# Quantised attention with int8 rounding, heads in 32-row quadrants, and two heads per instruction

**Profiler page.** The page is one execution under the profiler, slowest core; times in us unless marked ns, Lnnn a source line. Parts: engine busy times, 40 slices in busy tenths (PEclk is TensorE's granted clock), DMA queues, the critical chain, the costliest instruction groups (busy, mean ns, idle before and its releaser), DMA issues.

```text
span 1592.8 us, 24448 instructions
## 1 busy us (share of the span) xinstructions
PE 1320.8 (83%) x7332; PEld 850.3 (53%) x7414; DVE 1052.8 (66%) x2935; ACT 827.8 (52%) x1670; POOL 626.2 (39%) x1103
## 2 busy tenths in 40 slices
PE   4888899898776687999848888998986766779997
PEld 1333567643444465777624445776434444557775
DVE  4556444456898866888745553444569978678886
ACT  1344344434887654666414442344358977555664
POOL 3123121102787634544421231212037876435443
PEclk8567899999999787999956678999989997979999
DMA  6000000000000010111000000000000000101110
GB/s 253 1 1 1 1 1 0 1 0 1 2 2 2 1 50 18 41 47 49 22 22 1 1 1 0 1 1 1 0 1 2 2 1 8 47 14 51 43 42 28
DMA packets 16786, 30.23 MB, mean 19 GB/s; under 512 B 1465, under 2 KB 7047, under 8 KB 16263
## 3 DMA queue, kind: packets, MB, share of 16 engines
q1 hardware_dynamic: 16647, 28.57, 5.6%
HBM read 27.52 MB, written 1.05 MB: 18 GB/s over the span
## 4 chain that ended last, share of the span: by engine, by line
PE 32%; POOL 6%; DVE 5%; issue 4%; ACT 3%; POOLq 0%; DVEq 0%; ACTq 0%
POOL shared_bd L1585 3%; PE low_banks L913 2%; PE bank L754 2%; PE low_banks L915 2%; PE low_banks L914 2%; PE low_banks L771 2%; PE low_banks L780 2%; PE bank L628 2%; PE low_banks L901 1%; PE low_banks L829 1%; PE low_banks L903 1%; PE low_banks L902 1%; PE low_banks L722 1%; PE bank L838 1%; PE low_banks L825 1%
## 5 line engine op out<-in xcount | busy, mean ns | idle before, releaser
L1613 POOL TENSOR_SCALAR hidden_r<-shared_bd 128x512 fp32r<-128x512 f32 x256 | 188.2, 736 | 225.1 <-ACT shared_bd L1110 199.0
L1473 DVE TENSOR_TENSOR hidden_r<-shared_bd,hidden_r 128x512 fp32r<-128x512 f32 x256 | 188.0, 748 | 59.3 <-POOL hidden_r L1613 59.2
L1585 POOL TENSOR_SCALAR shared_bd<-shared_bd,drin 128x512 bf16<-128x512 f32 x256 | 194.8, 761 | 71.0 <-DVE drin L1419 53.0
L861 PE MATMUL low_banks<-cb,shared_bd 128*128 128x128 bf16 x1024 | 111.3, 237 | 98.0 <-POOL shared_bd L1585 54.9
L1096 ACT ACTIVATE shared_bd<-shared_bd 128x512 f32<-128x512 f16 x256 | 159.6, 625 | 53.0 <-DVE shared_bd L1431 28.2
L1110 ACT ACTIVATE shared_bd<-low_banks,small 128x512 f32<-128x512 f32 x172 | 118.3, 689 | 118.4 <-DVE hidden_r L1473 83.2
L1334 DVE CUSTOM_DVE_ANT_0 low_banks<-low_banks,cb 128x128 f32<-128x128 f32 (+3 forms) x256 | 119.2, 517 | 58.3 <-PE low_banks L722 58.0
L861 PEld LDWEIGHTS low_banks<-cb,shared_bd 128*128 128x128 bf16 x1024 | 68.0, 104 | 165.5 <-POOL shared_bd L1585 127.9
L913 PE MATMUL low_banks<-hidden_r,weights_r 128*128 128x512 f32 x256 | 110.2, 430 | 15.3 <-DVE hidden_r L1473 14.4
L1413 DVE COPY shared_bd<-low_banks 128x512 bf16<-128x512 bf16 x256 | 105.4, 412 | 20.6 <-PE low_banks L861 19.4
L1089 ACT ACTIVATE shared_bd<-low_banks 128x512 f16<-128x512 f32 x172 | 102.3, 596 | 19.1 <-PE low_banks L853 6.0
(11 more groups left out here) (260 smaller groups left out, 3301.0 us busy)
## 6 DMA issues: line engine op xcount, KB each, us to landing
w1F<-in_f_w SPq DMA_DIRECT2D x32, 256.0 KB, 2.7
w2F<-in_f_w SPq DMA_DIRECT2D x32, 256.0 KB, 2.7
wBk<-in_b_wk SPq DMA_DIRECT2D x1, 1536.0 KB, 12.1
cb<-in_const_b SPq DMA_DIRECT2D x1, 1024.0 KB, 6.0
wBq<-in_b_wq SPq DMA_DIRECT2D x1, 1024.0 KB, 8.8
out<-shared_acf SPq DMA_DIRECT2D x4, 256.0 KB, 2.4
X<-in_x SPq DMA_DIRECT2D x4, 256.0 KB, 2.9
small<-in_w_small SPq DMA_DIRECT2D x1, 709.0 KB
```

The costliest lines, as they stand in the source:

```text
L861: last = tr(bf_bank(2 + j % 2)[:, k * P:k * P + P], Pb[:, j % 3, k * P:k * P + P], ident_b)
L1473: v.tensor_tensor(hl[:, j % 3, :], hid1[:, j % 2, :], hh[:, j % 3, :], ALU.subtract) \
L1585: g.tensor_scalar(Pb[:, j % 3, :], Ed[:, j % 3, :], drin[:, j % 4:j % 4 + 1], 8.0, ALU.mult, ALU.add).then_inc(rs["d_p4"], 1)
L1613: g.tensor_scalar(hh[:, i % 3, :], hid1[:, i % 2, :], 1.0, 1.0, ALU.mult, ALU.mult).then_inc(rs["f_hi"], 1)
```

**Timings so far.**

| | before |
|---|---|
| time, median of 3 | 1597.74 us |
| lowest and highest | 1590.57 and 1603.36 us |
| the profiled execution's own time | 1594.41 us |
| its span in the profile | 1592.8 us |
| mean granted clock of TensorE | 0.885 |
| PE busy | 1320.8 us (83%) |
| DVE busy | 1052.8 us (66%) |
| ACT busy | 827.8 us (52%) |
| POOL busy | 626.2 us (39%) |

**Computes.**

```python
def quantize(x, width=8, frac=4):
    q = clip(round(x * 16), -128, 127) / 16
H = 16; D = C // H                                  # 16 heads of 8 channels
xq = quantize(x)                                    # x is layer-normed
q = einsum('bnc,oc->bno', xq, quantize(Wq))         # into heads
k, v = einsum('bnc,oc->bno', xq, quantize(Wkv))     # into heads
attn = einsum('bhnd,bhmd->bhnm', quantize(q), quantize(k))
attn = softmax(quantize(attn * D ** -0.5), axis=-1)
z = einsum('bhnm,bhmd->bhnd', quantize(quantize(attn)), quantize(v))
out = einsum('bnc,oc->bno', quantize(z), quantize(Wproj)) + bproj
```

**Patch.** Scores, projections and weights are rounded by writing them as 8-bit integers instead of adding 1536 in 16-bit floats and clipping. The query and key weights are laid out with each head of 8 channels at the start of 32 rows, so that four heads share a projection of 128 rows and a head's scores are a product over its 32 rows; the masked queries are gone, and each slot has four query and four key projections instead of one each. A step of stage D is now a pair of heads: 64 steps. Rounding, reciprocal and the copy out of PSUM take two heads in one instruction; exponentials, normalising, transposes and products with the values are as many as before. ScalarE rounds every fourth pair, VectorE the others. The transposes of a pair come three steps behind its scores, the product with the values four; one accumulator bank takes the place of two, and the output projection and what follows it become a piece of their own. The core of the diff:

```diff
-MAGIC = 1536.0
-QLO, QHI = MAGIC - 128.0, MAGIC + 127.0
...
-ROUND_V = 3
+ACT_ROUNDS = 4
...
-_place("C", 18, "D", 0, "Q")
-_place("C", 19, "D", 0, "K")
-_place("C", 20, "D", 0, "V")
+for _n in range(NG):
+    _place("C", 18 + 2 * _n, "D", 0, f"Q{_n}")
+    _place("C", 19 + 2 * _n, "D", 0, f"K{_n}")
+_place("C", 25, "D", 0, "V")
 _place("C", 26, "C", 1, "Y")
...
+for _n, _p in enumerate(("T", "Q0", "K0", "Q1", "K1", "Q2", "K2", "Q3", "K3", "V")):
+    _place("D", 10 + 2 * _n, "D", 1, _p)
+_place("D", 9, "D", 1, "xq")
+for _g in range(SLOTS * T):
+    _place("D", 8 * _g + 14, "D", _g // T, f"P{_g % T}")
...
-        y16 = at([P, 3, S], F16)
-        Ed = at([P, 3, S], F32)
-        Pb = at([P, 3, S], BF16)
-        PTd = at([P, 3, S], BF16)
+        y8 = at([P, 3, 2, S], I8)
+
+        at = carver(shared_acf)
+        Ed = at([P, 4, S], F32)
+        Pb = at([P, 4, S], BF16)
+        PTd = carver(masked_v[:, T * VSTRIDE - FC:])([P, 2, 2 * S], BF16)
...
-            by_v = (j + 1) // ROUND_V
-            return (rs["d_y16v"], by_v) if (j + 1) % ROUND_V == 0 else (rs["d_y16"], j + 1 - by_v)
+        def rounded(u):
+
+            by_act = (u + ACT_ROUNDS - 1) // ACT_ROUNDS
+            return (rs["d_ya"], by_act + 1) if u % ACT_ROUNDS == 0 else (rs["d_yv"], u + 1 - (by_act if u else 0))
...
+                            o = (int(name[1]) + NG * (name[0] == "K")) * P
+                            last = mm(b7[:], wD[:, o:o + P], xqT[:], start=True, stop=True)
+                        elif stage == "D" and name[0] == "P":
+                            last = mm(b7[:, 0:P], zq[:], wD[:, 2 * NG * P + D:], start=True, stop=True)
...
+                    ND = SLOTS * T * PAIRS
                     for i in range(STEPS["D"]):
...
+                        if i < ND:
+                            s, t, p = i // (T * PAIRS), i // PAIRS % T, i % PAIRS
+                            if i % (T * PAIRS) < PAIRS and p % 2 == 0:
+                                pe.wait_ge(rs["dq_ready"], DQ[s, f"K{p // 2}"])
+                            if i >= 2:
+                                pe.wait_ge(*rounded(i - 2))
+                            for h in range(2):
+                                last = mm(bank[2 * (i % 2) + h][:], QD[rows(p, h), s, p // 2, t * P:t * P + P],
+                                          KD[rows(p, h), s, p // 2, :], start=True, stop=True)
+                            last.then_inc(rs["d_s"], 1)
+                        j = i - 3
+                        if 0 <= j < ND:
+                            pe.wait_ge(rs["d_p4"], 2 * j + 2)
                             if j >= 2:
                                 pe.wait_ge(rs["d_ptc"], j - 1)
-                            for k in range(T):
-                                last = tr(bf_bank(2 + j % 2)[:, k * P:k * P + P], Pb[:, j % 3, k * P:k * P + P], ident_b)
+                            for h in range(2):
+                                for k in range(T):
+                                    o = h * S + k * P
+                                    last = tr(bf_bank(4 + j % 2)[:, o:o + P], Pb[:, 2 * (j % 2) + h, k * P:k * P + P],
+                                              ident_b)
                             last.then_inc(rs["d_pT"], 1)
...
+                        j = i - 4
+                        if 0 <= j < ND:
+                            s, p, g = j // (T * PAIRS), j % PAIRS, j // PAIRS
+                            if j % (T * PAIRS) == 0:
                                 pe.wait_ge(rs["d_vm"], s + 1)
-                            if h == 0:
-                                if g >= 2:
-                                    pe.wait_ge(rs["d_xadd"], g - 1)
+                            if p == 0:
+                                if g:
+                                    pe.wait_ge(rs["d_z8"], g)
                                 for k in range(T):
-                                    mm(bank[4 + g % 2][:, 0:P], Vq[:, s, k, :], neg8[:], start=(k == 0), stop=False)
+                                    mm(bank[6][:, 0:P], Vq[:, s, k, :], neg8[:], start=(k == 0), stop=False)
                             pe.wait_ge(rs["d_ptc"], j + 1)
...
+                            for h in range(2):
+                                for k in range(T):
+                                    o = (2 * p + h) * P
+                                    last = mm(bank[6][:, 0:P], Vmd[:, k, o:o + P],
+                                              PTd[:, j % 2, h * S + k * P:h * S + k * P + P], start=False,
+                                              stop=(p == PAIRS - 1 and h == 1 and k == T - 1))
                             last.then_inc(rs["d_pv"], 1)
...
                         pieces("D", i)
-                    pe.wait_ge(rs["d_xadd"], SLOTS * T)
+                    pe.wait_ge(*rounded(ND - 1))
+                    pe.wait_ge(*rounded(ND - ACT_ROUNDS))
+                    pe.wait_ge(rs["d_ptc"], ND)
+                    pe.wait_ge(rs["d_z8"], SLOTS * T)
...
+                    ND = SLOTS * T * PAIRS
                     for i in range(STEPS["D"]):
-                        if i < 2 * UNITS and (i + 1) % ROUND_V:
+                        if i < ND and i % ACT_ROUNDS == 0:
                             act.wait_ge(rs["d_s"], i + 1)
                             if i >= 3:
...
+                                act.wait_ge(rs["d_exp"], 2 * i - 4)
+                            av(y8[:, i % 3], score2[i % 2], ACT.Copy, scale=DSCALE).then_inc(rs["d_ya"], 1)
+                        j = i - 1
+                        if 0 <= j < ND:
+                            act.wait_ge(*rounded(j))
+                            for h in range(2):
+                                if j >= 2:
+                                    act.wait_ge(rs["d_p4"], 2 * j - 3 + h)
+                                av(Ed[:, 2 * (j % 2) + h, :], y8[:, j % 3, h, :], ACT.Exp, scale=1.0 / GRID,
+                                   accum_out=dsum[:, j % 2, h:h + 1]).then_inc(rs["d_exp"], 1)
...
+                            dst = Vq[:, s].rearrange("p t d -> p (t d)") if name == "V" else \
+                                (QD if name[0] == "Q" else KD)[:, s, int(name[1]), :]
+                            v.tensor_copy(dst, ph[:]).then_inc(rs["dq_ready"], 1)
+                            dve.wait_ge(rs["dq_ready"], DQ[s, name])
+                        elif stage == "D" and name[0] == "P":
+                            t = int(name[1])
+                            dve.wait_ge(full, n + 1)
+                            v.scalar_tensor_tensor(X[:, s, t, :], b7[:, 0:P], GRID ** -2, X[:, s, t, :], ALU.mult,
+                                                   ALU.add).then_inc(free, 1)
+                            dve.wait_ge(free, n + 1)
+                            chain(v.tensor_tensor(X[:, s, t, :], X[:, s, t, :], bpD[:], ALU.add))
+                            stats(s, (t,), t == T - 1)
...
-                        v.tensor_scalar(Qmd[:, k % 4, :], QTd[:, k // UNITS, qt * P:qt * P + P],
-                                        headmask[:, h:h + 1], 1.0, ALU.mult, ALU.mult).then_inc(rs["d_qmv"], 1)
...
                     for i in range(STEPS["D"]):
-                        if i in (0, UNITS + 7):
-                            s = i // UNITS
-                            dve.wait_ge(rs["dq_ready"], 3 * s + 3)
+                        if i in (0, T * PAIRS + 4):
+                            s = 1 if i else 0
+                            dve.wait_ge(rs["dq_ready"], DQ[s, "V"])
                             if s:
-                                dve.wait_ge(rs["d_pv"], UNITS)
+                                dve.wait_ge(rs["d_pv"], T * PAIRS)
                             v.tensor_copy(vdiag(Vmd), Vq[:, s].rearrange("p t (h c) -> p t h c", c=DK)) \
                                 .then_inc(rs["d_vm"], 1)
-                        j = i - 6
-                        if 0 <= j < 2 * UNITS:
+                        j = i - 3
+                        if 0 <= j < ND:
                             dve.wait_ge(rs["d_pT"], j + 1)
...
+                            if j >= 2:
+                                dve.wait_ge(rs["d_pv"], j - 1)
+                            v.tensor_copy(PTd[:, j % 2, :], bf_bank(4 + j % 2)).then_inc(rs["d_ptc"], 1)
+                        if i < ND and i % ACT_ROUNDS:
                             dve.wait_ge(rs["d_s"], i + 1)
                             if i >= 3:
-                                dve.wait_ge(rs["d_exp"], i - 2)
-                            v.tensor_scalar(y16[:, i % 3, :], score[i % 3][:], DSCALE, MAGIC, ALU.mult,
-                                            ALU.add).then_inc(rs["d_y16v"], 1)
+                                dve.wait_ge(rs["d_exp"], 2 * i - 4)
+                            v.tensor_scalar(y8[:, i % 3], score2[i % 2], DSCALE, None, ALU.mult).then_inc(rs["d_yv"], 1)
                         j = i - 1
...
+                        if 0 <= j < ND:
+                            dve.wait_ge(rs["d_exp"], 2 * j + 2)
```

(123 more changed lines are left out.)

111 lines of the change are left out of this document (17 added, 94 removed).

**After the run.** New time over old: 1.0221, so slower.

| | before | after |
|---|---|---|
| time, median (4 runs each) | 1595.83 us | 1629.77 us |
| ratio, 95% interval | | 1.0221, 1.0189 to 1.0252 |
| the profiled execution's own time | 1594.41 us | 1628.89 us |
| its span | 1592.8 us | 1627.1 us |
| stage D, first score to next stage's first product, per pass | 182.5 and 182.2 us | 195.9 and 195.8 us |

What follows compares the result with a forecast made beforehand. The short pipeline's chain was to bound the plain stretch, VectorE the end. 22 us gained near the end, less some 3 us a pass for projections, left about 16 us: 1582 us, range 1543 to 1616 us.

Steps and rivals of the forecast that it cites:

- Less work on VectorE: In stage D, clips and masks go and roundings widen: VectorE needs 1.85 us, 0.4 us less for each pair.
- The plain pace of the short pipeline: In stage D, one reciprocal to the reciprocal two pairs later takes some 4.3 us with handoffs, 2.15 us a pair.
- 2.35 us with the wait against 2.3 us before: In stage D's plain stretch, time for two heads after and before the change: hardly any gain.
- The wait for the read-out: In stage D, with one accumulator bank, TensorE waits after every eight pairs: 1.5 us, 0.2 us a pair.
- A gain of 0.5 us in each of the last 22 pairs of a pass: Near stage D's end, where VectorE itself was called the limit: 22 us in all.
- Six more projections: Before stage D's first head, each copied by ScalarE and then VectorE: some 3 us given back in each pass.
- The slower way that was named: In stage D, TensorE's clock falls and transposes double: 0.4 us a pair, 128 pairs, about 1633 us; slower had chance 0.20.

**Why the prediction was wrong.**

The prediction was 1582 us, 14 us faster; the kernel took 1629.77 us, 34 us slower. The main cause is the one accumulator bank whose read-out stands last in VectorE's step: with nothing changed but that the read-out comes first in the step, the kernel took 1598.79 us, a ratio of 1.0044 to the kernel before in place of 1.0221, and TensorE's waits for it fell from 30.6 to 13.3 us. That is 28 of the 34 us lost. Whether a second bank would do the same was not run. The Trainium skill, "PSUM — Partial Sum Buffer", section "PSUM bank collisions raise a hardware error", says to guard PSUM by bank and group of 32 rows and not by address; by it a block can't use the free columns of the bank while the last one is read, so the turn from one to the next is a handoff. No run here shows a collision.

- Less work on VectorE: right, but it gave no time by itself. VectorE was busy for 157 us of each pass's 183 us, and for 139 us of 196 us after.
- The plain pace of the short pipeline, estimated at 2.15 us a pair: near. The gaps between two read-outs average 2.3 to 2.4 us. With the read-out early, bringing transposes and products one pair later changed the first 43 gaps of a pass (a gap is the time from one pair's reciprocal on VectorE to the next) from 101.0 us to 98.5 us only, so the depth is not what mainly sets them. The pace before, read as 2.3 us for two heads from one window, was 2.5 us over these 43 gaps (108.3 us). And 2.35 us with the wait against 2.3 us before, over the 84 pairs outside the last 22 of each pass, is a loss of 4 us by the prediction's own figures, which its sum put at nothing.
- The wait for the read-out, put at 1.5 us in eight pairs: mis-sized. A pair with it takes 4.3 to 5.6 us against 2.3, so 2 to 3.3 us. The term had TensorE's wait but not all that it then does before VectorE can go on: twelve products, the scores and eight transposes. In one case, with a projection of the second sequence among them, these took 3.45 us from the read-out's end (421.64 us in the timeline after) to that of the transposes (425.09 us).
- A gain of 0.5 us in each of the last 22 pairs of a pass, as VectorE alone was taken to be the limit there: this step failed, and it carried the whole forecast gain. The trace of the kernel before does not bear out its premise. Its windows (VectorE is the third busy time) show VectorE busy for 38.5 of 40 us in the plain stretch and for 50.1 of 60 us near the end:

```profile
440.00:460.00 20.00, 14.58 (x164) 9.44 (x165) 19.15 (x79) 18.29 (x47) 16.47 (x27) 1.00 0.01 2
460.00:480.00 20.00, 14.25 (x156) 9.04 (x158) 19.39 (x75) 17.68 (x46) 16.39 (x26) 1.00 0.01 2
...
500.00:520.00 20.00, 13.37 (x148) 10.49 (x147) 17.58 (x72) 14.62 (x38) 11.87 (x20) 1.00 0.01 2
520.00:540.00 20.00, 13.96 (x128) 9.62 (x130) 14.40 (x57) 15.51 (x43) 16.33 (x29) 0.83 0.00 1
540.00:560.00 20.00, 12.30 (x93) 8.32 (x94) 18.07 (x59) 11.14 (x29) 11.45 (x14) 0.66 0.02 3
```

With the change the last 20 gaps grew from 65.2 to 74.4 us. After the change the order of the lists is the limit there, too: three read-outs, and a piece of the next cross-attention that TensorE comes to before GpSimd has made its input, 10.98 us for one pair. With the pieces of the next stages three pairs later and nothing else, the kernel took 1614.09 us (ratio 1.014) and the 20 gaps 66.9 us. The prediction did not ask how far each engine now is behind the others when it reaches those pieces. Forecast and result differ by 20 us there in each pass, 40 of the 48 us in all; a part of it are the three read-outs.
- Six more projections, put at 3 us a pass: 4.8 us. Of the nine instructions on VectorE that turn them into 16-bit floats, five come after it has added up the last products of the mixture of experts ahead of the attention, one each 1.2 us, through one staging tile.
- The slower way that was named gave almost the measured time (1633 us) by another mechanism, which is a coincidence. TensorE's granted clock did fall in the stage, from 0.89 to 0.73 as a mean of its two levels of 1.2 and 2.4 GHz, but a transpose then took 259 ns in the plain stretch, in place of 225 ns, and not twice as long. With TensorE's idle time filled with products that nobody reads the clock rose to 0.84 and 0.87, and the kernel still took 1624.36 us; with the early read-out alone it was 0.78, and the kernel was 28 us faster. The Trainium skill, "TensorE: Matmul & The Clock Gate", section "Part 1: The HAM clock gate", says that the clock is set by how busy TensorE has been recently; the rise from 0.73 to 0.87 with the idle time filled agrees.

With early read-out, a pipeline one pair longer and later pieces the kernel took 1581.2 us, 0.9913 of the time before: the work taken away is worth about 1% once part of the waits is gone. That this is close to the predicted 1582 us is luck, as it took three edits that the prediction did not have. What holds the plain pace at 2.3 us a pair was not settled. With the pipeline one pair longer VectorE is busy for 17.2 of 20 us there, and while the second sequence's projections run the gaps repeat every eight pairs (3.3, 1.5, 3.1, 1.8, 2.4, 1.5, 3.3 and 3.2 us in one turn); the gap of 1.5 us, at every fourth pair, holds no rounding on VectorE, as ScalarE does it. Another share between the two was not tried.

**What to carry to other kernels.**

When work is taken from the busiest engine and the steps get larger, write down for each buffer with one copy where in the consumer's step it is read, and what the producer must still do behind that read before the consumer gets its next input: the stall is that whole stretch, not the wait alone. Pieces placed by step number must be placed anew when the lag between the engines changes, since a piece that waits blocks all that stands behind it in the same list. A lower clock beside a new wait may be only its effect: filling the idle time, and a run that takes the wait away, tell the two apart.

**What the runs showed of the hardware.**

Two score products in different groups of 32 rows took together what one took over all 128 rows. After, and before (timelines):

```profile
451.79 0.39 PE L861 MATMUL low_banks<-shared_bd 32*128 32x512 bf16 x2
```

```profile
451.77 0.38 PE L853 MATMUL low_banks<-shared_bd,Qmd 128*128 128x512 bf16 x1
```

So the quadrants halve the scores' time on TensorE, which here wasn't the limit. VectorE's rounding of 128 x 1024 into 8-bit integers took 1.22 us, that of 128 x 512 into 16-bit floats 0.68 us: 1.19 and 1.33 ns for each element of a row. Length and type changed together, so the part of each is not shown; twice the heads in one instruction saved about a tenth.
